# An audio tower on one core: the last tile's later heads are finished in the next batch, and VectorE's slices are placed by step load

## The diff under test

Six things are changed. (1) For the last tile, five miss/fold pairs, the two `found` slices behind them, one away/near pair and the copy of the indices (`LATE`) leave the front and run in steps 0 to 8 of the batch that needs them; its ranks are then copied straight into `rank_dense`, and its indices are transposed by a piece of their own in step 9. (2) `places` counts an assumed load of VectorE in each step and fills each step up to 3.32 us with slices, cut finer than before, where it gave every step 3.0 us; parts, values, queries and gathered sums are placed in windows, in the step with the smallest assumed TensorE load. (3) Scores of the first tile may be made from step 3, not 4, the next batch's row is loaded before the step's hand-over, and `promote` runs after step 0, not 1, and copies less. (4) One ScalarE table set, with exp and ln both, is loaded once by hand. (5) The probabilities are divided by their sum on ScalarE and turned by a plain transpose; before, ScalarE scaled an identity matrix and TensorE multiplied by it. (6) The rank product of the late tile waits, in steps 16 and 64, for the late copies.

```diff
@@ -630,97 +630,147 @@
                     nc.vector.tensor_tensor(uu[:, p, :], cen[:, p, :], sd[:, p % 2, :], ALU.mult).then_inc(s_u, 1)
 
 
+QUARTER = 4
+
+
+def by_groups(name, count, each):
+
+    return [(f"{name}_{at}", each * QUARTER) for at in range(0, count, QUARTER)]
+
+
 SLICES = [
-    ("max_a", 1.1), ("max_b", 1.1), ("where_a", 1.75), ("where_b", 1.45), ("where_c", 1.45),
-    ("strike_a", 1.75), ("strike_b", 1.45), ("strike_c", 1.45), ("next_a", 1.1), ("next_b", 1.1),
-    ("nwhere_a", 1.75), ("nwhere_b", 1.45), ("nwhere_c", 1.45), ("lists", 1.3), ("cand", 1.5), ("cand_rows", 1.3),
-    ("best", 1.1), ("best_where", 1.2), ("best_strike", 2.3), ("best_next", 1.1), ("best_last", 2.3),
-    ("exponents", 0.8), ("counts", 2.2), ("miss_0", 1.25), ("fold_0", 1.15), ("miss_1", 1.25), ("fold_1", 1.15),
-    ("miss_2", 1.25), ("fold_2", 1.15), ("weights", 1.0), ("miss_3", 1.25), ("fold_3", 1.15), ("miss_4", 1.25), ("fold_4", 1.15),
-    ("miss_5", 1.25), ("fold_5", 1.15), ("found", 1.45),
-    ("away_0", 1.85), ("near_0", 1.9), ("away_1", 1.85), ("near_1", 1.9),
-    ("ready", 0.6),
+    *by_groups("max", 2 * H, 0.128), *by_groups("where", 2 * H, 0.2), *by_groups("strike", 2 * H, 0.2),
+    *by_groups("next", 2 * H, 0.128), *by_groups("nwhere", 2 * H, 0.2), ("lists", 0.9), ("cand", 0.95), ("cand_rows", 0.85),
+    *by_groups("best", H, 0.12), ("bwhere", 0.8), *by_groups("bstrike", H, 0.18), *by_groups("bnext", H, 0.12), ("blast", 1.55),
+    ("exponents", 0.8), ("counts", 1.8), ("miss_0", 1.25), ("fold_0", 1.2), ("miss_1", 1.25), ("fold_1", 1.2),
+    ("miss_2", 1.25), ("weights", 1.0), ("fold_2", 1.2), ("miss_3", 1.25), ("fold_3", 1.2), ("miss_4", 1.25), ("fold_4", 1.2),
+    ("miss_5", 1.25), ("fold_5", 1.2), ("found", 1.6),
+    ("away_0", 1.85), ("near_0", 1.8), ("away_1", 1.85), ("near_1", 1.8),
...
+LATE = [
+    ("miss_3", 1.25), ("fold_3", 1.2), ("miss_4", 1.25), ("fold_4", 1.2), ("miss_5", 1.25), ("fold_5", 1.2), ("found_b", 0.9),
+    ("miss_0", 1.25), ("fold_0", 1.2), ("miss_1", 1.25), ("fold_1", 1.2), ("found_c", 0.6),
+    ("away_0", 1.85), ("near_0", 1.8), ("index", 0.4),
+]
...
-SHARE = 3.0
+    gone = {"miss_0", "fold_0", "miss_1", "fold_1", "sums"} if c < LASTC else {name for name, _ in LATE} | {"away_1", "near_1", "ready"}
+    return [(name, 0.4 if name == "found" and c == LASTC else cost) for name, cost in SLICES if name not in gone]
...
 ITEMS = [(h, c) for h in (7, 0, 1, 2, 3, 4, 5, 6) for c in range(NT)]
 OLD = 5 * NT
+STEP = 3.32
 SIM_AT = [2 + m * 8 // 3 for m in range(len(ITEMS))]
 TURN_AT = [at + 4 for at in SIM_AT]
-QUERY_AT = {4: 12, 6: 24, 0: 50, 2: 52}
-VALUE_AT = {h: SIM_AT[3 * k] + 1 for k, h in enumerate((7, 0, 1, 2, 3, 4, 5, 6))}
-EAT_AT = [0, 5, 10, 14, 20, 27, 34, 41, 49, 57]
+QUERY_IN = {4: (6, 36), 6: (10, 52), 0: (26, STEPS - 3), 2: (44, STEPS - 3)}
+VALUE_IN = {h: (SIM_AT[3 * k] - 2, SIM_AT[3 * k] + 3) for k, h in enumerate((7, 0, 1, 2, 3, 4, 5, 6))}
+EAT_IN = [(at, at + 3) for at in (0, 5, 10, 14, 20, 27, 34, 41, 49, 56)]
 FLIP_AFTER = 2
 AHEAD = 4
-PART_AT = {1: 3, 2: 19, 3: 35, 4: 48, 0: 54}
+SCORE_AT = 3
+LATE_TURN_AT = 9
+PART_IN = {1: (3, 9), 2: (17, 24), 3: (33, 40), 4: (42, 54), 0: (56, 62)}
...
+    vector = [1.2 if p >= CORNER else 0.9 for p in range(STEPS + 8)]
+    tensor = [2.6 if p >= CORNER else 3.2 if p % HALF == 0 else 2.25 if p % 8 == 0 else 1.95 for p in range(STEPS + 8)]
...
+    room = [0.0]
+    for p in range(STEPS):
+        room.append(room[-1] + max(STEP - vector[p], 0.0))
+    spent = 0.0
+
+    def spend(step, cost):
+        for p in range(step + 1, STEPS + 1):
+            room[p] = max(room[step], room[p] - cost)
+
     def put(key, cost, earliest):
         nonlocal spent
-        spent = max(spent, SHARE * earliest)
-        dve[key] = int(spent / SHARE)
+        spent = max(spent, room[earliest])
+        dve[key] = max(p for p in range(STEPS) if room[p] <= spent + 0.5 * cost)
         spent += cost
...
+    for name, cost in LATE:
+        put((name, LASTC), cost, 0)
+        here = dve[name, LASTC]
+        if name == "found_b":
+            slot(1, here + 1, ("rank_b", LASTC), 0.25)
+        if name == "found_c":
+            slot(1, here + 1, ("rank_c", LASTC), 0.15)
+        if name == "index":
+            assert here < LATE_TURN_AT
...
-                    if p == 1:
+                    if p == 0:
...
             def batch(n, kind):
+                if kind != "last":
+                    sp.wait_ge(s_ucur, n + 1)
+                    sp.wait_ge(s_X, n * STEPS + 1)
+                    row(n + 1)
                 sp.wait_ge(s_cur, n + 1)
                 sp.dma_start(h_now[0:64], hu[0, bass.ds(n, 1)].rearrange("o d t -> (o d) t")).then_inc(s_h, 16)
-                if kind != "last":
-                    sp.wait_ge(s_X, n * STEPS + AHEAD)
-                    row(n + 1)
...
-                            for h in range(DH):
+                            for h in range(DH if c < LASTC else 1):
                                 last = mm(ps[:, 6, h * TT:(h + 1) * TT], found[:, CH + h].rearrange("p s k -> p (s k)"), hv["ident"][0:TT, 0:TT])
                             last.then_inc(s_rk, 1)
-                        if name == "rank2":
-                            free(1, kind, n, key)
-                            for h in range(CH):
-                                last = mm(ps[:, 6, h * TT:(h + 1) * TT], found[:, h].rearrange("p s k -> p (s k)"), hv["ident"][0:TT, 0:TT])
-                            last.then_inc(s_rk2, 1)
                         if name == "turn":
                             free(1, kind, n, key)
                             pe.wait_ge(s_fi, f + 1)
-                            nc.tensor.transpose(ps[0:D + ALLD, 6, 0:TT], mz[:], ident[0:TT, 0:TT])
+                            maxima = nc.tensor.transpose(ps[0:D + ALLD, 6, 0:TT], mz[:], ident[0:TT, 0:TT])
+                            if c == LASTC:
+                                maxima.then_inc(s_ft, 1)
+                                continue
...
+            def late_ranks(name, kind, n):
+                free(1, kind, n, (name, LASTC))
+                pe.wait_ge(s_eq2, n * 2 + (1 if name == "rank_b" else 2))
+                for i, h in enumerate(range(CH + 1, ALLD) if name == "rank_b" else range(CH)):
+                    last = mm(ps[:, 6, i * TT:(i + 1) * TT], found[:, h].rearrange("p s k -> p (s k)"), hv["ident"][0:TT, 0:TT])
+                last.then_inc(s_rk2, 1)
+
+            def late(kind, n):
+                free(1, kind, n, ("late", LASTC))
+                pe.wait_ge(s_li, n + 1)
+                nc.tensor.transpose(ps[:, 6, 128:128 + TT], idxd[:], ident[0:TT, 0:TT])
+                nc.tensor.transpose(ps[:, 6, 256:256 + TT], ewd[:], ident[0:TT, 0:TT]).then_inc(s_lt, 1)
...
-                    last = mm(ps[0:TT, 6, j * TT:(j + 1) * TT], prob[:, m % 2, j * TT:(j + 1) * TT], dg[:, m % 2, :])
+                    last = nc.tensor.transpose(ps[0:TT, 6, j * TT:(j + 1) * TT], prob[:, m % 2, j * TT:(j + 1) * TT], ident[0:TT, 0:TT])
...
-                act.wait_ge(s_empty[1], emptied(1, kind, b - 1, ("rank2", LASTC)))
-                act.wait_ge(s_um, b * NT + NT)
-                nc.scalar.copy(u_dense[:], u_front[:])
-                nc.scalar.copy(rank_dense[:], rank_front[:]).then_inc(s_cur, 1)
+                act.wait_ge(s_empty[1], emptied(1, kind, b - 1, ("turn", LASTC)))
+                act.wait_ge(s_um, b * LASTC + LASTC)
+                nc.scalar.copy(u_dense[:], u_front[:]).then_inc(s_ucur, 1)
+                nc.scalar.copy(rank_dense[:, 0:T], rank_front[:, 0:T])
+                early = [side[:, T:DH * T].rearrange("p (h t) -> p h t", h=DH - 1)[:, :, 0:LASTC * TT] for side in (rank_dense, rank_front)]
+                nc.scalar.copy(*early).then_inc(s_cur, 1)
...
-            def scaled_identity(m, n):
+            def normalise(m, n):
+                J = (ITEMS[m][1] + 1) * TT
                 act.wait_ge(s_ri, count(n, m) + 1)
-                nc.scalar.activation(dg[:, m % 2, :], ident[0:TT, 0:TT], ACT.Copy, scale=mx[:, 2, m:m + 1]).then_inc(s_dg, 1)
+                nc.scalar.activation(prob[:, m % 2, 0:J], prob[:, m % 2, 0:J], ACT.Copy, scale=mx[:, 2, m:m + 1]).then_inc(s_pn, 1)
...
+            nc.scalar.preload_act_table_set("natural_log_exp_and_others")
...
+            def late(p, kind, n):
+                for name, _ in LATE:
+                    if dve_at[name, LASTC] == p:
+                        front_slice(name, LASTC, kind, n)
+                if dve_at["turned", LASTC] == p:
+                    dve.wait_ge(s_lt, n + 1)
+                    if not is_first(n, 1):
+                        dve.wait_ge(s_rf, n * NU + RING)
+                    turned(LASTC)
...
```

More of the change, by code:

```diff
@@ L665, in places, with slot @@
 def places():
     dve, act, bank = {}, {}, ({}, {})
-    spent = 0.0
-    def slot(which, earliest, key):
+    vector = [1.2 if p >= CORNER else 0.9 for p in range(STEPS + 8)]
```

(114 more changed lines are left out.)

419 lines of the change are left out of this document (223 added, 196 removed).

## What the kernel has to compute

```python
def _pk(x, Wq_pk, pk_keys):                       # 8 heads, 64 keys a side
    q = (x @ Wq_pk).reshape(b, n, 2, 8, 32).transpose(2, 0, 1, 3, 4)
    sim = jnp.einsum('pbnhd,pkhd->pbnhk', q, pk_keys)
    scores, idx = jax.lax.top_k(sim, 16)
    index = idx[0][..., :, None] + (idx[1] * 64)[..., None, :]      # 256 candidates
    score = scores[0][..., :, None] + scores[1][..., None, :]
    final_scores, pk_idx = jax.lax.top_k(score, 16)
    return softmax(final_scores), take_along_axis(index, pk_idx)

kv_scores, indices = _pk(x, Wq_pk, pk_keys)
k = einsum('bnhk,bnhkd->bnhd', kv_scores, keys_table[ind])         # 16 rows of 4096 a head
v = einsum('bnhk,bnhkd->bnhd', kv_scores, values_table[ind])
attn = softmax(where(causal, einsum('bihd,bjhd->bhij', q, k), neg))
out = einsum('bhij,bjhd->bhid', attn, v).reshape(b, n, 512) @ Wo
```

## Baseline

| what | value |
|---|---|
| median of 3 runs | 5672.43 us |
| the profiled execution's own time, its span | 5717.41 us, 5715.6 us |
| PE busy | 4461.4 us (78%) |
| PE weight loads busy (beside PE) | 2922.6 us (51%) |
| DVE (VectorE) busy | 4149.2 us (73%) |
| ACT (ScalarE) busy | 2381.2 us (42%) |
| POOL (GpSimd) busy | 2630.5 us (46%) |
| chain that ended last, by engine | DVE 29%, PE 24%, issue 14%, another core or an unknown queue 11%, ACT 4% |

### Its profile

How to read it: one execution, slowest core, us unless ns; L and a number is a source line. 1 busy time by engine, 2 the same in 40 slices (tenths; PEclk the granted TensorE clock), 3 DMA queues, 4 the chain that set the end, 5 groups by cost and what they waited for, 6 DMA issues and landing times.

```text
span 5715.6 us, 105503 instructions
## 1 busy us (share of the span) xinstructions
PE 4461.4 (78%) x28801; PEld 2922.6 (51%) x28801; DVE 4149.2 (73%) x16693; ACT 2381.2 (42%) x5639; POOL 2630.5 (46%) x2915
## 2 busy tenths in 40 slices
PE   6677772168888888888888888888888888888888
PEld 4555551035555555555555555555555555555556
DVE  4677767558687878787878787878787878787833
ACT  3333331124444444444444444444444444444444
POOL 0011101253555555555555555555555555555551
PEclk8999995579999999999999999999999999999999
DMA  1000002022222323222322232323232323232321
GB/s 43 1 0 0 0 2 57 22 67 72 80 83 84 88 77 91 76 85 80 89 77 86 81 89 77 91 74 90 75 89 76 91 76 94 71 94 74 96 74 57
DMA packets 160562, 389.43 MB, mean 68 GB/s; under 512 B 65847, under 2 KB 69943, under 8 KB 159612
## 3 DMA queue, kind: packets, MB, share of 16 engines
q1 hardware_dynamic: 78876, 215.14, 12.0%
q0 software_dynamic: 81120, 167.81, 11.2%
HBM read 379.87 MB, written 4.61 MB: 67 GB/s over the span
## 4 chain that ended last, share of the span: by engine, by line
DVE 29%; PE 24%; issue 14%; another core or an unknown queue 11%; ACT 4%; DVEq 1%; DMA 0%; ACTq 0%; POOL 0%; POOLq 0%
PE ps L990 24%; DVE w L1656 5%; DVE topi L1461 3%; DVE miss L1587 3%; DVE top L1455 2%; ACT ex L1305 2%; DVE miss L1592 2%; DVE sc L1467 2%; DVE idxf L1626 1%; DVE sm L1666 1%; DVE left L1425 1%; DVE wmat L1646 1%; DVE cs L1467 1%; DVE away L1594 1%
## 5 line engine op out<-in xcount | busy, mean ns | idle before, releaser
L977 POOL DMA_INDIRECT rows<-table_dram,idxT x2528 | 2542.3, 1006 | 2160.3 <-PE ps L990 884.6
L990 PE MATMUL ps<-w,dtab 128*128 128x375 f32 (+1 forms) x6144 | 1814.2, 430 | 6.3 <-issue 5.9
L1656 DVE SCALAR_TENSOR_TENSOR w<-ps,ex 128x750 f32<-128x750 f32 (+1 forms) x1152 | 1108.5, 962 | 917.7 <-ACT ex L1305 366.7
L990 PEld LDWEIGHTS ps<-w,dtab 128*128 128x128 f32 x6144 | 1047.3, 199 | 392.8 <-issue 80.0
L1305 ACT ACTIVATE ex<-ps 128x750 f32<-128x750 f32 (+1 forms) x1152 | 946.7, 822 | 550.6 <-PE ps L990 367.1
L990 PE MATMUL ps<-rank_dense,half 128*128 128x375 bf16 (+1 forms) x2432 | 563.6, 323 | 377.8 <-DVE w L1656 299.4
L990 PE MATMUL ps<-parts,half 128*128 128x375 bf16 x2176 | 561.7, 341 | 193.9 <-ACT ex L1305 152.3
L990 PEld LDWEIGHTS ps<-rank_dense,half 128*128 128x128 bf16 x2432 | 207.5, 100 | 854.0 <-DVE w L1656 524.4
L491 POOL COPY states<-n_h 64x32 f32 (+1 forms) x375 | 76.7, 205 | 750.6 <-DVE n_h L480 750.6
L382 PE MATMUL ps<-which,bias 128*64 128x256 bf16 (+2 forms) x3123 | 397.5, 280 | 8.7 <-DVE which L461 8.7
L990 PEld LDWEIGHTS ps<-parts,half 128*128 128x128 bf16 x2176 | 208.2, 108 | 366.9 <-ACT ex L1305 198.7
(11 more groups left out here) (223 smaller groups left out, 6666.0 us busy)
## 6 DMA issues: line engine op xcount, KB each, us to landing
dtab<-dense_dram SPq DMA_DIRECT2D x256, 512.0 KB
dtab<-corner_dram SPq DMA_DIRECT2D x128, 512.0 KB
rows<-table_dram,idxT POOLq DMA_INDIRECT x2528
xin<-x_dram SPq DMA_DIRECT2D x16, 187.5 KB
early<-early_dram SPq DMA_DIRECT2D x1, 1800.5 KB, 9.2
half<-halves_dram POOLq DMA_DIRECT2D x1, 1680.0 KB, 12.7
rows_in<-hh SPq DMA_DIRECT2D x16, 93.8 KB, 2.2
rows_in<-uu SPq DMA_DIRECT2D x16, 93.8 KB, 2.2
```

Source lines behind the costliest of these rows:

```text
L977: nc.gpsimd.indirect_dma_start(out=rows[:, PLACES[u] * GROUP + j, :], out_offset=None, in_=table[:, :], in_offset=bass.IndirectOffsetOnAxi ...
L990: return nc.tensor.matmul(out_, lhsT, rhs, start=start, stop=stop, skip_group_check=open_bank)
L1656: nc.vector.scalar_tensor_tensor(w[:, p % 2, :, 0:wide], ps[:, 2:4, 0:wide], float(K), ex[:, p % 2, :, 0:wide], ALU.is_lt, ALU.mult).then_ ...
```

## Expected

VectorE was taken to bound a batch's middle, hand-over and TensorE its ends. Floor about 255 us plus 7 us friction gives 262 against 286 us; fifteen batches save 360 us, so 5672 becomes 5310 us, range 5180 to 5480 us.

## Timing with the edit

The kernel now needs 5.1% less time.

The changed kernel took 5375.35 us (median of 4 runs, 5371.56 to 5392.24) beside 5670.05 us before (median of 4, 5661.45 to 5675.15). The ratio is 0.9488, with a 95% interval of 0.9471 to 0.9504: 5.1% faster, 295 us.

What follows compares the result with a forecast made beforehand.

Steps and rivals of the forecast that it cites:

- VectorE bounds the middle of a batch: Attention batch with a front: VectorE full mid-batch, 14.7 of 15 us, TensorE at 11.0; at the start both idle.
- The floor: Attention batch with well spread VectorE load: about 255 us, from the last batch's 70 steps in 246 us, 253 for 72.
- 7 us of friction: Added to the batch floor because VectorE needs 3.07 us of every 3.6 us step; gives 262 us against 286 us.
- The transposes: Plain transposes replacing scaled-identity products on TensorE: about 6 us a batch back, some 40% of 15.8 us.
- The score, rank and turn products: The front's products on TensorE, missing from the last batch; estimated at 8 us a batch, added to the floor.
- The base of the subtraction: Whole-kernel time: fifteen batches at 24 us saved, 360 us, taken off 5672 us to give 5310 us.
- Prologue and last batch trade the late slices evenly: Both ends of the run: late slices moved between prologue and last batch, claimed to balance evenly.
- The single table: ScalarE: removes six table loads a batch of 1.28 us, 7.7 us, partly on the path, counted inside the gain.
- The other side: Hand-over lengthens about 5 us a batch and TensorE's order sets the middle: near 5730 us; slower given 0.06.

## Afterwards

### Why the prediction was right, and where its terms were off

The main cause of the 5.1% is that VectorE's slices for the next batch no longer crowd into part of the 72 steps. Its busy time did not change (221 us a batch in both kernels, 4149 and 4140 us in all); a batch went from 285.0 to 263.0 us. With the placement alone, every operation kept as before, the kernel took 0.976 of the time before, and TensorE's idle time fell from 47.1 to 37.8 us a batch; with the table and the transposes added 0.970; and moving the last tile's later work into the first steps of the next batch, where VectorE had been busy 15.7 of 33.5 us, took it to 0.949. The last step is the largest after the placement. Thinner slices over six more steps, with nothing else changed in the kernel before, gave only 0.995. What the rest of the placement owes to VectorE's room by load, to the finer slices, to TensorE's pieces in the lighter steps and to the earlier hand-over was not separated, except that the changed kernel with the same room for slices in every step stood at 0.963.

**VectorE bounds the middle of a batch, hand-over and TensorE its ends.** Right. Before, VectorE was busy 30.6 to 33.0 us of 35.4 in the six middle eighths of a batch and 16 us in the first and the last. Taking work from TensorE and ScalarE there gained nothing: with only the plain transposes and the single table, the kernel before went to 1.006 of its time, and a batch of its trace from 285.0 to 284.5 us. In the changed kernel the transposes are worth 1.04 points (0.959 with the scaled identity put back). That TensorE is now closer to the bound fits this: it is busy 87% of the time from 1450 to 4450 us, before 83%.

**The floor, read from the last batch, which has no front beside it: 253 us for 72 steps, 255 us with the front's products, less the transposes, and 7 us of friction.** Right in sum: 262 us forecast, 263.0 us measured, and in part by luck. The transposes were put at 6 us of TensorE's time a batch; 48 of them measured 5.8 us less (217 ns against 337 ns of busy time each). The score, rank and turn products were put at 8 us; their groups in the trace of before add up to 110.1 us from 1450 to 4450 us, 10.5 us a batch:

```profile
L990 PE MATMUL ps<-keymat,u_front 70*125 70x512 f32 x132 | 70.1, 612 | 0.0
L990 PE MATMUL ps<-half,found 125*128 125x125 bf16 x144 | 14.6, 218 | 0.0
L1031 PE MATMUL ps<-cst,mz 125*70 125x125 f32 x31 | 8.7, 282 | 0.0
L1033 PE MATMUL ps<-cst,ewd 125*128 125x125 f32 x31 | 8.4, 270 | 0.0
L1032 PE MATMUL ps<-cst,idxd 125*128 125x125 f32 x31 | 8.3, 269 | 0.0
```

The 7 us of friction had no row behind them. With the measured terms 5.3 us are left for it (263.0 - 253 - 10.5 + 5.8), so an underestimate of 2.5 us and an overestimate of 1.7 us nearly cancelled.

**The base of the subtraction.** This is the term that was mis-sized. The prediction took 286 us a batch from a profiled execution of 5717 us, and took the saving off a median of 5672 us. That execution was 45 us slower than the median it was subtracted from. Between the two profiled executions the gain is 346 us, near the 360 us forecast; between the medians it is 295 us. So 51 of the 65 us by which 5310 us fell short of 5375 us come from this step, and 14 us from the batches and the two ends. Why that execution was slower is not on record; in two later sessions the same kernel took 5685 to 5719 us. A batch of a median run of before was shorter than 286 us: spread over 16 batches, 45 us is 2.8 us each, which would make it some 282 us and the saving some 19 us a batch. This division is worked out and not measured.

**Prologue and last batch trade the late slices evenly.** Wrong, and the late slices are the smaller part of both ends. The first hand-over came at 1104.2 instead of 1128.4 us, 24.2 us earlier; with the placement alone it came at 1112.5 us, so 15.9 us of this are not the late slices. The stretch from the last hand-over to the end grew from 283.6 to 288.5 us, 4.9 us: up to VectorE's last weights `w`, behind which TensorE has only the last attention to finish, it shrank from 237.9 to 234.5 us although it took in the late slices, and behind them it grew from 45.7 to 54.0 us, where the granted clock fell from 0.93 to 0.65. With the scaled identity back in the changed kernel that last stretch took 45.4 us at 0.93, so the growth is the transposes'. Together with 17.6 us in the first batch and 309.0 us in the fourteen others, these make the 346 us: 24.2 + 17.6 + 309.0 - 4.9.

**The single table takes 7.7 us a batch from ScalarE, partly on the path.** The loads are gone, as the groups from 1100 to 5400 us of the kernel before show, which have no counterpart after:

```profile
L1291 ACT ACT_TABLE_LOAD x46 | 59.0, 1283 | 0.8
L1305 ACT ACT_TABLE_LOAD x46 | 59.0, 1283 | 0.8
```

What this is worth in time was not measured alone. Together with the transposes it brought 0.6 points (0.976 to 0.970) on the new placement before the late move. The Trainium skill, "ScalarE: Activation LUTs", section "What ACT_TABLE_LOAD costs", gives 1283 ns for a load, which this trace has to the nanosecond, and adds 1380 ns of drain; only the load has a record here. The same page of the Trainium skill, section "Table sets: the hidden batching unit", names the set that holds both exp and ln, and one set indeed served both here.

**The other side, a longer hand-over, which would have ended near 5730 us.** It did not come. In the 16 us around seven hand-overs (8 us on either side of the start of the copy of `u_dense`) TensorE was busy 11.9 us on average before and 12.0 us after, and VectorE 4.4 and 6.6 us. The hand-over comes one step earlier in the batch after, so the two stretches do not hold quite the same work. One window of each, before and then after:

```profile
3430.20:3446.20 16.00, 12.44 (x88) 9.24 (x89) 4.68 (x7) 6.45 (x12) 8.19 (x9) 0.89 0.40 117
```

```profile
2974.60:2990.60 16.00, 11.84 (x81) 8.94 (x80) 7.19 (x10) 6.51 (x11) 9.46 (x10) 1.00 0.58 181
```

What the prediction did not name is that the slices must also be laid by the load of each step. With late work, cuts and windows kept and only the room made the same in every step, the kernel stood at 0.963, 1.5 points worse, though VectorE was busy no more than 30.0 of 34 us in any eighth of a batch.

### What to carry to other kernels

When two engines are each busy about 80% of a loop and neither is full, cut one iteration into eighths and look at each engine in each: a stretch that one of them fills beside one that it spends idle is time to be had by moving work, with nothing removed. A stretch of the same loop that runs without the movable work (here the last batch) gives the floor: 253 us, and the loop came down to 263 us. Work taken off the engine that is not the bound shows only after the load is level (here the transposes and the table gained nothing before, and the transposes alone 1.0% after), so such parts are to be tried again once it is; and a saving read from a profiled execution is to be taken off that execution's own time, not off the median. An operation that is cheaper in the loop can cost time where little else runs: look at the end of the run by itself.

### What the runs showed of the hardware

The clearest effect on TensorE's clock lies at the end of the run, behind the last weights, where TensorE does only the last batch's attention. In the four kernels that turn the probabilities with the scaled identity this stretch ran at a granted clock of 0.86 to 0.93 and took 45.4 to 47.7 us; in the four with plain transposes it ran at 0.62 to 0.66 and took 53.2 to 55.2 us. The granted clock has two levels, 1.00 (2.4 GHz) and 0.50 (1.2 GHz). In the kernel before with the transposes and the single table, TensorE was busy 2.9 of 5 us ahead of the fall, and the clock then stood at 0.50 in most of the rest; in the kernel before, TensorE was busy 3.6 of 5 us, and the clock fell for a few microseconds and was back at 1.00. The five microseconds ahead of the fall and the ten behind it, first before, then with the transposes:

```profile
5675.60:5680.60 5.00, 3.63 (x18) 2.40 (x18) 1.31 (x6) 2.65 (x9) 0.00 (x0) 1.00 0.00 2
5680.60:5685.60 5.00, 4.48 (x23) 4.05 (x24) 1.04 (x6) 2.18 (x7) 0.00 (x0) 0.66 0.02 3
5685.60:5690.60 5.00, 3.40 (x23) 2.64 (x23) 1.18 (x7) 2.45 (x9) 0.00 (x0) 1.00 0.00 0
```

```profile
5673.60:5678.60 5.00, 2.93 (x13) 1.84 (x12) 1.31 (x6) 3.35 (x10) 0.00 (x0) 0.95 0.01 2
5678.60:5683.60 5.00, 4.43 (x19) 3.75 (x19) 0.46 (x3) 1.63 (x6) 0.00 (x0) 0.50 0.00 0
5683.60:5688.60 5.00, 4.02 (x15) 3.15 (x15) 1.31 (x6) 2.80 (x8) 0.00 (x0) 0.50 0.00 0
```

The Trainium skill, "TensorE: Matmul & The Clock Gate", section "Part 4: PE-mode transpose", says that a transpose does not count as busy for the clock the way a product does. The last stretch of all eight kernels agrees.

In the middle of the run, where many products stand between the transposes, no such split shows. On the kernel before, the transposes and the single table lowered the mean granted clock of the whole execution from 0.932 to 0.923, part of it at the end, and the table products from 1450 to 4450 us went from 504 to 510 ns. In the changed placement the kernel with the scaled identity had 0.934 and the one with transposes 0.940, and table products of 498 and 493 ns; but these two traces come from different sessions, in which the kernel before took 5707 and 5670 us, so the order of the two says nothing certain.

The placements between stood low as well: 0.927 for placement alone, 0.923 with the late work in the front, and 0.923 with the same room in every step, where the table products took 501 ns against 493 ns in the changed kernel. So some of the 1.5 points of the same room in every step, and some of the 2.1 points of the late move, may be clock: TensorE was busy 232.8 and 234.1 us a batch in these two, against 229.4 us in the changed kernel. What sets the clock apart in the middle of these kernels stays open.
